# A transformer kernel: values and softmax denominators from one stationary block, wide score maxima, and convolution weights loaded first

**Profiler page.** How to read it: one execution, slowest core, us unless ns; L and a number is a source line. 1 busy time by engine, 2 the same in 40 slices (tenths; PEclk the granted TensorE clock), 3 DMA queues, 4 the chain that set the end, 5 groups by cost and what they waited for, 6 DMA issues and landing times.

```text
span 376.0 us, 8335 instructions; the slowest of 8 cores (365.2 to 376.0 us)
## 1 busy us (share of the span) xinstructions
PE 329.4 (88%) x3007; PEld 275.6 (73%) x3007; DVE 273.3 (73%) x937; ACT 210.0 (56%) x431; POOL 108.2 (29%) x199
## 2 busy tenths in 40 slices
PE   0699989999989889879798798998898999999995
PEld 0689866777768668658677576786675799898994
DVE  8644754877676577647578767968858789999993
ACT  2135242877777496776478577676734234524341
POOL 8000020422132131132343523374763502010000
PEclk9999995999998898998799999999999999999998
DMA  7962833242253321120121112000000303030500
GB/s 115 166 99 69 222 102 117 67 125 56 69 166 90 92 67 32 35 67 31 38 67 39 34 62 68 0 4 2 1 2 1 122 1 121 2 121 17 136 16 17
DMA packets 31427, 25.00 MB, mean 66 GB/s; under 512 B 6154, under 2 KB 30067, under 8 KB 30873
## 3 DMA queue, kind: packets, MB, share of 16 engines
q1 hardware_dynamic: 30390, 23.88, 23.8%
q10 hardware_dynamic: 995, 0.58, 1.0%
HBM read 14.01 MB, written 0.60 MB: 39 GB/s over the span
## 4 chain that ended last, share of the span: by engine, by line
PE 37%; DVE 15%; SPq 13%; issue 13%; DMA 9%; ACT 7%; POOL 6%; DVEq 0%; POOLq 0%; ACTq 0%
SPq L522 7%; DMA kst<-att_parts 7%; PE bank L1456 6%; PE bank L1465 5%; SPq L515 4%; PE bank L781 4%; PE bank L346 3%; PE bank L1216 3%; PE bank L821 3%; PE bank L768 2%; PE bank L800 2%; DVE att_negm L589 2%; DMA emb_w<-in_L_tok_conv_w_dram 2%; PE bank L840 2%; DVE att_xm L665 2%
## 5 line engine op out<-in xcount | busy, mean ns | idle before, releaser
L589 DVE TENSOR_REDUCE att_negm<-bank 99x2 f32<-99x394 f32 x128 | 69.0, 560 | 25.9 <-PE bank L781 24.8
L695 ACT ACTIVATE att_E<-bank 99x396 f32<-99x396 f32 (+1 forms) x128 | 58.8, 499 | 26.5 <-PE bank L768 24.8
L781 PE MATMUL bank<-kst,qst 112*99 112x198 f32 x256 | 52.7, 303 | 12.0 <-DMA kst<-att_parts 9.9
L781 PEld LDWEIGHTS bank<-kst,qst 112*99 112x99 f32 x256 | 36.8, 183 | 21.3 <-DMA kst<-att_parts 12.8
L768 PE MATMUL bank<-qst,kst 114*99 114x198 f32 (+1 forms) x256 | 48.9, 296 | 0.6 <-ACT att_E L695 0.4
L768 PEld LDWEIGHTS bank<-qst,kst 114*99 114x99 f32 (+1 forms) x256 | 35.5, 185 | 4.8 <-ACT att_E L695 2.8
L546 POOL TENSOR_TENSOR att_ve<-att_mv,eps 99x2 f32<-99x2 f32 x16 | 3.1, 196 | 97.2 <-DVE att_mv L603 97.2
L800 PE MATMUL bank<-att_E,vblk 98*32 98x198 f32 (+1 forms) x512 | 28.7, 342 | 1.7 <-ACT att_E L695 1.5
L800 PE MATMUL bank<-att_E,oblk 98*32 98x198 f32 (+1 forms) x512 | 28.5, 340 | 0.0
L346 PE MATMUL bank<-emb_w,emb_img 112*98 112x128 f32 x128 | 24.2, 355 | 2.2 <-DMA emb_w<-in_L_tok_conv_w_dram 2.0
L346 PEld LDWEIGHTS bank<-emb_w,emb_img 112*98 112x98 f32 x128 | 23.3, 267 | 2.5 <-DMA emb_w<-in_L_tok_conv_w_dram 2.1
(11 more groups left out here) (218 smaller groups left out, 816.8 us busy)
## 6 DMA issues: line engine op xcount, KB each, us to landing
qst<-att_parts SPq DMA_DIRECT2D x48, 99.0 KB, 2.6
kst<-att_parts SPq DMA_DIRECT2D x96, 49.5 KB, 2.3
tail_spread<-weights_dram SPq DMA_DIRECT2D x4, 1096.0 KB, 5.6
emb_img<-in_x_dram SPq DMA_DIRECT2D x12, 196.0 KB, 6.7
tail_ew<-in_L_ffn_w_dram SPq DMA_DIRECT2D x1, 1024.0 KB
tail_ew<-in_L_ffn_w_dram SPq DMA_DIRECT2D x2, 512.0 KB
layers_w_qkv<-in_L_tok_qkv_w_dram SPq DMA_DIRECT2D x1, 576.0 KB
layers_fc<-in_L_tok_fc_w_dram SPq DMA_DIRECT2D x1, 512.0 KB
```

The costliest lines, as they stand in the source:

```text
L589: dve.tensor_reduce(negm[p][:, c_, g::PAIRS], src, AX.X, ALU.max, negate=True).then_inc(maxed, 1)
L695: act.activation(E[c_][0:nk, g, :, :], score_bank[u % 2][0:nk, 0:2 * NTP].rearrange("p (j t) -> p j t", j=2), ACT.Exp, scale=HD ** -0.5).t ...
L781: mm = pe.matmul(max_bank[u % 2][0:CP, j * NTP:(j + 1) * NTP], qst[q4][0:GUARD, g, c_ * CP:(c_ + 1) * CP], kst[q4][j][0:GUARD, g, :], star ...
```

**Timings so far.**

| | before |
|---|---|
| time, median of 3 runs | 376.95 us (376.86 to 378.1) |
| profiled execution | 377.81 us, span of its slowest core 376.0 us |
| spans of the 8 cores | 365.2 to 376.0 us |
| mean granted TensorE clock of the 8 cores | 0.956 (the slowest) to 0.995 (the fastest) |
| TensorE busy | 329.4 us, 88% of the span |
| VectorE busy | 273.3 us, 73% |
| ScalarE busy | 210.0 us, 56% |
| GpSimd busy | 108.2 us, 29% |

**Computes.**

```python
patches = x.reshape(B, 3, GRID, P, GRID, P).transpose(0, 2, 4, 1, 3, 5).reshape(B, NPATCH, 3 * P * P)
tok = patches @ conv_w + conv_b                      # 196 tokens of 768 -> 128
h = jnp.concatenate([cls, tok], axis=1) + pos_embed  # 197 tokens
for i in range(DEPTH):                               # 4 layers, 8 heads of 16
    y = layernorm(h, ln1_w[i], ln1_b[i])
    q, k, v = split(y @ qkv_w[i] + qkv_b[i])
    attn = jax.nn.softmax(jnp.einsum('bhnd,bhmd->bhnm', q, k) * scale, axis=-1)
    o = jnp.einsum('bhnm,bhmd->bhnd', attn, v).transpose(0, 2, 1, 3).reshape(B, NTOK, DIM)
    h = h + (o @ proj_w[i] + proj_b[i])
    y = layernorm(h, ln2_w[i], ln2_b[i])
    h = h + (gelu(y @ fc1_w[i] + fc1_b[i]) @ fc2_w[i] + fc2_b[i])
```

**Patch.**

- `values`: the stationary block of a head is now its 16 values and 16 ones beside each other. One product per head and key block gives the numerators on 16 partitions and the denominators on the 16 beside them; heads 2g and 2g+1 stand in two column ranges. The products with `oblk` are gone.
- ScalarE takes logarithm and exponential over both column ranges; a scale and a bias per partition make the logarithm of the rows with numerators zero. VectorE exchanges the 16-partition halves (`stream_shuffle`) and multiplies over both ranges.
- `project_out` contracts over both column ranges, with a `w_proj` that has zeros in the rows of the other half, and so has two matmuls where one stood. These weights are loaded by 8 DMAs in place of one, after a memset.
- `scores_for_max` makes both heads of a pair with one matmul of 396 columns in place of two of 198.
- The convolution weights are loaded first, by two DMAs in place of six, and the first image in two halves; the row biases move from ScalarE's queue to SyncE's.
- The order of the steps on every engine is written anew, also in the two later blocks.

```diff
-    C.kst = [[sb(f"kst{q}{j}", [128, PAIRS, NTP], F32R) for j in range(2)] for q in range(STACKS)]
+    C.kst = [sb(f"kst{q}", [128, 2, PAIRS, NTP], F32R) for q in range(STACKS)]
...
+    def load_convolution(half):
+        if half == 0:
+            sp.wait_ge(set_up, W_ZERO)
+        cw = A["L0_tok_conv_w"].rearrange("(c r x) d -> r c x d", c=3, x=PT)
+        sp.dma_start(w[RIGHT * half:RIGHT * half + RW, :, :], cw[:, :, HP * half:HP * half + HP, :]).then_inc(conv_in, 16)
...
+    def load_first_image(half):
+        load_rows(0, 7 * half, 7 * half + 7, rest_loaded if half else loaded[0])
...
+    def rows_of_ones():
+        dve.wait_ge(set_up, IDENT_READY)
+        by_half = C.ident[:, :].rearrange("p (g r) -> p g r", r=32)
+        for k in range(2):
+            dve.tensor_reduce(C.half_rows[:, k:k + 1], by_half[:, :, HD - HD * k:2 * HD - HD * k], AX.XY, ALU.add)\
+               .then_inc(rows_ready, 1)
...
-    load(C.w_proj[:, :, :], of("proj_w").rearrange("l p n -> p l n"))
+    sp.wait_ge(C.set_up, PROJ_ZERO)
+    for a in range(HEADS):
+        g, j = a // 2, a % 2
+        load(C.w_proj[32 * g:32 * g + HD, :, j, :], of("proj_w")[:, HD * a:HD * a + HD, :].rearrange("l p n -> p l n"))
...
-        dve.tensor_tensor(oT[p][:, :], pv_bank[:, 0:NTP], rden[:, :], ALU.mult).then_inc(o_ready, 1)
+        dve.stream_shuffle(oT[p][:, :, :], rden[:, :, :], [*range(HD, 2 * HD), *range(HD)]).then_inc(swapped, 1)
+        dve.wait_ge(swapped, i + 1)
+        dve.tensor_tensor(oT[p][:, :, :], pv_bank[:, 0:2 * NTP].rearrange("p (j t) -> p j t", j=2), oT[p][:, :, :],
+                          ALU.mult).then_inc(o_ready, 1)
...
-        act.activation(lden[:, :], pv_bank[:, NTP:2 * NTP], ACT.Ln).then_inc(logged, 1)
+        if i == 0:
+            act.wait_ge(M.rows_ready, 2)
+        if i >= 1:
+            act.wait_ge(swapped, i)
+        act.activation(rden[:, :, :], pv_bank[:, 0:2 * NTP].rearrange("p (j t) -> p j t", j=2), ACT.Ln,
+                       scale=C.half_rows[:, 0:1], bias=C.half_rows[:, 1:2]).then_inc(logged, 1)
         act.wait_ge(logged, i + 1)
-        if i >= 1:
-            act.wait_ge(o_ready, i)
-        act.activation(rden[:, :], lden[:, :], ACT.Exp, scale=-1.0).then_inc(rden_ready, 1)
+        act.activation(rden[:, :, :], rden[:, :, :], ACT.Exp, scale=-1.0).then_inc(rden_ready, 1)
...
-        for j in range(2):
-            mm = pe.matmul(max_bank[u % 2][0:CP, j * NTP:(j + 1) * NTP],
-                           qst[q4][0:GUARD, g, c_ * CP:(c_ + 1) * CP], kst[q4][j][0:GUARD, g, :],
-                           start=True, stop=True)
-        mm.then_inc(max_sum, 1)
-
-    def values(i, c_, what):
+        pe.matmul(max_bank[u % 2][0:CP, 0:2 * NTP], qst[q4][0:GUARD, g, c_ * CP:(c_ + 1) * CP], kst[q4][0:GUARD, :, g, :],
+                  start=True, stop=True).then_inc(max_sum, 1)
+
+    def values(i, c_):
...
         for j in range(2):
             for g in range(PAIRS):
-                lhs = vblk[q4][0:nk, c_, 2 * g + j, :] if what == 0 else oblk[0:nk, j, :]
-                mm = pe.matmul(pv_bank[32 * g:32 * g + 32, what * NTP:(what + 1) * NTP], lhs,
-                               E[c_][0:nk, g, j, :], start=(c_ == 0 and what == 0 and j == 0),
-                               stop=(c_ == 1 and j == 1), skip_group_check=True)
-        if what == 1:
-            mm.then_inc(pv, 1)
+                mm = pe.matmul(pv_bank[32 * g:32 * g + 32, j * NTP:(j + 1) * NTP], vblk[q4][0:nk, c_, 2 * g + j, :],
+                               E[c_][0:nk, g, j, :], start=(c_ == 0 and j == 0), stop=(c_ == 1 and j == 1),
+                               skip_group_check=True)
+        mm.then_inc(pv, 1)
...
         for c_ in range(2):
-            mm = pe.matmul(out_bank[0:CP, c_ * D:(c_ + 1) * D], oT[p][:, c_ * CP:(c_ + 1) * CP],
-                           C.w_proj[:, l, :], start=True, stop=True)
+            for j in range(2):
+                mm = pe.matmul(out_bank[0:CP, c_ * D:(c_ + 1) * D], oT[p][:, j, c_ * CP:(c_ + 1) * CP],
+                               C.w_proj[:, l, j, :], start=(j == 0), stop=(j == 1))
...
             def _(sp):
+                M.load_convolution(1)
+                M.load_convolution(0)
+                sp.wait_ge(M.gap_zero, 1)
+                M.load_first_image(0)
+                M.load_first_image(1)
+                M.load_image(1)
                 load_first_qkv(sp, C, A)
-                M.load_image(0)
-                M.load_convolution()
-                for u in range(1, 4):
-                    M.load_image(u)
+                M.load_image(2)
+                M.load_image(3)
                 L.stack_high(0)
                 L.stack_low(0)
+                load_row_biases(sp, C, A)
                 load_layer_weights(sp, C, A)
                 L.store_guard(0)
```

More of the change, by code:

```diff
@@ L1610, in _ @@
                 M.fill_stacks()
-                for u in range(0, 4):
+                for u in range(0, 3):
                     L.first_rstd(u)
@@ L1812, in _ @@
                 L.second_norm(3)
+                L.maximum(5, 4)
                 L.low_parts(6)
-                L.maximum(5, 4)
+                L.maximum(5, 5)
+                L.maximum(5, 6)
                 L.values_with_bias(5)
-                for u in range(5, 8):
-                    L.maximum(5, u)
+                L.maximum(5, 7)
                 L.mlp_residual(3)
@@ L2165, in _ @@
                 L.hidden(0)
-                L.exponential(1, 7)
+                for u in range(5, 8):
+                    L.exponential(1, u)
                 L.guard(2)
@@ L2172, in _ @@
                 L.high_parts(4)
-                for u in range(2, 6):
+                for u in range(2, 8):
                     L.exponential(2, u)
@@ L2195, in _ @@
                 L.first_scaled(6)
-                for u in range(2, 6):
+                L.exponential(4, 2)
+                L.exponential(4, 3)
+                L.high_parts(6)
+                for u in range(4, 7):
                     L.exponential(4, u)
-                L.high_parts(6)
-                L.exponential(4, 6)
                 L.second_scaled(3)
@@ L2208, in _ @@
                 L.high_parts(7)
-                L.exponential(5, 4)
-                L.exponential(5, 5)
+                for u in range(4, 7):
+                    L.exponential(5, u)
                 L.second_scaled(4)
                 L.hidden(4)
-                L.exponential(5, 6)
                 L.exponential(5, 7)
@@ L2216, in _ @@
                 L.one_over_denominators(5)
+                L.exponential(6, 0)
                 L.first_scaled(8)
-                for u in range(0, 5):
+                L.exponential(6, 1)
+                L.exponential(6, 2)
+                L.high_parts(8)
+                for u in range(3, 7):
                     L.exponential(6, u)
-                L.high_parts(8)
-                L.exponential(6, 5)
-                L.exponential(6, 6)
                 L.second_scaled(5)
@@ L2262, in _ @@
                 L.one_over_denominators(9)
+                L.exponential(10, 0)
                 L.first_scaled(12)
-                L.exponential(10, 0)
-                L.exponential(10, 1)
+                for u in range(1, 4):
+                    L.exponential(10, u)
                 L.high_parts(12)
-                for u in range(2, 6):
+                for u in range(4, 7):
                     L.exponential(10, u)
@@ L2270, in _ @@
                 L.hidden(9)
-                L.exponential(10, 6)
                 L.exponential(10, 7)
@@ L2428, in _ @@
                 L.turn_maxima(0)
-                M.tree_round(4)
                 pe.wait_ge(L.g_ready, 1)
                 L.turn_first(2)
+                M.tree_round(5)
                 M.embed(3, 1)
-                pe.wait_ge(M.squares_copied, 9)
                 L.scores(0, 0)
-                M.tree_round(5)
                 L.scores(0, 1)
+                L.project_in(2)
+                L.scores(0, 2)
                 L.project_values(1)
-                for u in range(2, 5):
-                    L.scores(0, u)
@@ L2450, in _ @@
-                L.scores_for_max(1, 3)
-                L.scores_for_max(1, 4)
                 L.scores(0, 7)
-                for u in range(5, 8):
+                for u in range(3, 6):
                     L.scores_for_max(1, u)
-                L.values(0, 1, 0)
+                L.values(0, 1)
+                L.scores_for_max(1, 6)
+                L.scores_for_max(1, 7)
                 L.turn_maxima(1)
-                L.values(0, 1, 1)
+                L.scores_for_max(2, 0)
+                L.scores_for_max(2, 1)
@@ L2489, in _ @@
+                L.values(1, 1)
                 L.scores_for_max(3, 0)
@@ L2492, in _ @@
                 L.turn_first(4)
+                L.scores_for_max(3, 2)
                 L.scores(2, 0)
-                L.project_out(1)
                 L.scores(2, 1)
                 L.project_in(4)
+                L.project_out(1)
```

(70 more changed lines are left out.)

1008 lines of the change are left out of this document (477 added, 531 removed).

**Predicted.** TensorE, the fullest engine at 44.13 of 50 us in the attention stretch, was taken to set most of the pace. Sum: 377 less 15 (attention) less 2 (start) = 360 us, range 350 to 369.

**Outcome.** Change in run time: +2.5%.

The changed kernel takes 387.37 us (median of 10 runs, 385.22 to 393.04) against 377.53 us (374.91 to 379.51) for the kernel before: ratio 1.0253, 95% interval 1.0212 to 1.0294. The profiled execution took 388.83 us; the spans of its cores are 378.2 to 387.0 us, and every core got less clock than any did before: 0.908 to 0.943, mean 0.925, against 0.956 to 0.995, mean 0.973. The times of the experiments further on are medians of all 4 or 5 executions, while their ratios leave out the few in which the cores of one die ran at a visibly lower clock, so the two can differ by some tenths of a per cent.

The account below looks back on a forecast made before the run.

Parts of the forecast that it names:

- The doubled projection: Projection after the value products: its 11.1 us for 56 instructions are 0.8 us per item, so at most 0.8 us comes back.
- 22 us of TensorE work less: Attention stretch: net about 1.4 us less TensorE work per item over 16 items; new waits keep a third, leaving about 15 us.
- the way from the last value product to the projection: Logarithm, exponential, exchange and product on 396 columns: 2.1 us in place of 1.1, gap partly filled by other items' scores.
- The wide maxima: Score maxima on TensorE: one of two weight loads dropped, 0.05 us less per 0.41 us pair, 0.4 us per item.
- The start: First convolution, waiting for weights until 15.90 us: about 3 us earlier, 2 us net after more issues on SyncE's queue.
- The way named for a slower kernel: VectorE holds up maxima and projection, 1.4 us per item more than is saved: about 383 us; slower given 0.05.

**Why the prediction was wrong.**

The forecast was 360 us (350 to 369); the kernel takes 387.4 us, where the kernel before takes 377.5. What was forecast as a gain of 17 us is a loss of 10.

**The main cause**: the TensorE work that was removed bought next to nothing, while the longer way from the value products to the projection and the new order of steps cost time. With the longer way alone taken out of the changed kernel (no exchange, 198 columns, the right division left out of the computation) it took 381.5 us in place of 387.4, so 5.9 us less. The new order and the new start, with the old value block and the wide maxima, take 386.1 us, 7.8 us more than the 378.3 us of the kernel before. Between these two kernels (386.1 and 381.5 us) lie some 18 us of removed TensorE work, and they bring 4.6 us, hardly more than the noise. So the way from 378.3 to 387.4 us has three steps: 7.8 us for order and start, 4.6 us back for less work, 5.9 us for the longer way.

The new value block (values and ones in one stationary block, and the longer way) is no better off in the order of before: put alone into it, it makes 378.3 us into 406.3 us. Two parts of these 28 us were measured by themselves. The longer way alone, with all of TensorE's old work kept, took 390.5 us against 377.6 (13.0 us). Less TensorE work alone, the products with ones left out and nothing else changed, took 386.3 us against 377.6 (8.7 us). The doubled projection with its padded weights, and what the parts do to each other, was not tried alone; it would be the remaining 6 us if the parts simply added up.

- **That 22 us of TensorE work less would shorten the attention stretch, by about 15 us, is the step that failed.** TensorE was the fullest engine, at 44 of 50 us, and the prediction took its work for what sets most of the pace. Busy time doesn't show that: with 28 us less of it and nothing else changed the kernel took 386.3 us in place of 377.6, and in the new order 18 us less brought 4.6. In the first of these, on the mean of the cores, busy time fell by 10.8 us only (324.6 to 313.8) and idle time grew by 19.3 us; the granted clock fell from 0.973 to 0.933, and the same 56 matmuls of the query and key projection took 17.9 us in place of 15.2 on the slowest core. In the changed kernel the clock is 0.925, TensorE's busy time fell by 2.1 us only (329.4 to 327.3), though 28.4 us of products went and 10.4 us of projection came, and its idle time rose from 46.6 to 59.7 us. What was removed came back in part as longer durations of the instructions that stayed, and the rest became waiting.
- **That the lower clock is the reason why less work made the kernel slower** was argued and supported, not isolated. The busy times of the other engines changed by less than 1% (VectorE 274.9 us against 273.3, ScalarE 210.1 against 210.0). Making the value products twice in the changed kernel, 28 us of work, cost 10.8 us while the clock rose from 0.925 to 0.953. 37 us of matmuls that nobody reads, put at TensorE's waits, cost nothing in the kernel with less work (385.8 against 386.3 us) and 8.4 us in the changed kernel (395.7 us, clock 0.967). But in the former the clock was then 0.986, above the 0.973 of before, TensorE was as busy as before, and the kernel was still 8.2 us slower. So busy time and clock together don't set the time either, and how many of the 8.7 us are the clock's stays open.
- **That the way from the last value product to the projection grows from 1.1 to 2.1 us, with other items' scores to fill the gap in part**: the mechanism was named, its size was too small and its weight far too small. It grew from 1.17 to 2.49 us: logarithm 0.68, exponential 0.53, exchange 0.60, product 0.57. Part of what was missed is the logarithm's scale and bias, read from memory: it takes 0.68 us with them and 0.50 us on the same columns without them. The Trainium skill (page "ScalarE: Activation LUTs", section "What ACT_TABLE_LOAD costs") gives about 93 ns for each such operand; the trace agrees, with 0.18 us for two. With the longer way alone in the kernel before, TensorE's waits for the projection's input rose from 1.2 to 8.5 us. In the changed kernel this wait is only 1.5 us, and yet taking the longer way out gave 5.9 us back (381.5 us): its price doesn't stand in one row of the trace.
- **The doubled projection** at no more than 0.8 us per item was about right: 20.7 us for 14 items' worth of instructions where 11.1 us stood, 0.7 us per item.
- **The wide maxima** were forecast at 0.4 us per item, 6 us in all. Alone they gave 4.7 us (373.5 against 378.3 us), near the forecast, but not for its reason: a saved weight load was to make each pair 0.05 us shorter, and all 128 of them together keep TensorE busy for 50.1 us in place of 51.1 us (means of the cores). The nearness is in good part luck.
- **The start** was forecast 3 us earlier, 2 us net. The convolution began 5.4 us earlier, but the first statistics only 1.1 us (22.33 against 23.42 us), since VectorE then waited 4.34 us for the class token's row.
- **The new order of steps** was not priced, and it cuts both ways. With the new value block in both, the old order took 406.3 us and the new order, with the wide maxima and the new start, 387.4 us. With the old value block the same new order and start took 386.1 us against 378.3. A part of its cost lies at the end: from the last item's product of numerators and reciprocals on, the changed kernel takes 119.6 us and the one with the new order and the old value block 119.6 us too, where the kernel before takes 115.1 us (means of the cores). These 4.5 us are some two fifths of the loss, and no term of the forecast looked there. Which rewritten steps cost them was not tried.
- **The way named for a slower kernel**, VectorE holding up maxima and projection, was given 0.05 and was half right: with the longer way alone TensorE waited 8.5 us for the projection's input, but only 1.3 us for VectorE's maxima, against 1.1 us before. Its 383 us don't follow from its own price either: 1.4 us per item more than is saved would be 22 us over 16 items, some 399 us. The falling clock was on no side of the sum, though the page showed it: cores at 0.995 took 365.2 us and one at 0.956 took 376.0 us in the same execution.

**What to carry to other kernels.**

In a pipeline of in-order engines, the fullest engine need not be the one that sets the pace. Before removing its work, ask which wait that work was standing in: removing work that filled a wait gains little, and here TensorE's granted clock fell with it (0.973 to 0.933). Price a step between two engines by who waits behind it, and a hand-written order together with the operations that it was made for; here each lost with the other's. And compare the stretches behind the one that was changed, since a rewritten order can lose there too.

**What was not expected of the hardware.**

- Fewer matmuls and nothing else made a kernel slower: 386.3 against 377.6 us, at a clock of 0.933 against 0.973.
- 1.9 us of idle time in 3 us (104 to 107 us of the changed kernel) were followed by some 3.4 us at half rate, from about 108.4 to 112 us, in which TensorE was busy throughout. The clock was 1.00 in the wait and 0.50 in the work behind it.
- 37 us of matmuls that nobody reads, put at TensorE's waits in the kernel with less work, raised the clock from 0.933 to 0.986 and cost no time (385.8 against 386.3 us).
- One matmul of 396 columns took 0.392 us of busy time where two of 198 took 0.399 us (means of the cores, with the wide maxima alone and before): the second weight load was nearly hidden, and yet the kernel with the wide maxima alone was 4.7 us faster.
